# GRU cells of a graph layer computed with features on partitions, in 64x64 quarters of TensorE

## What was changed

A unit is now four slots instead of a group's two, and there are 8 units. Features lie on partitions: partitions 0 to 63 hold the edge cell and 64 to 127 the node cell, the free axis holds 512 nodes (two halves of 256). The weights are the stationary operand, as 64x64 float32 blocks, and sums and states stream past them 256 columns at a time; the four matmuls of one `cells_mm` use four different quarters of the array and two PSUM banks. There is no bias matmul: ACT adds the gate and candidate biases, and a DVE operation adds that of the hidden part. The states are turned once into HT by PE and copied by DMA into HD for the subtraction. `to_rows` turns a unit's new states back with four matmuls that also add the two cells, and `new_rows` scales them by the diagonal, adds them to x and takes the moments. The order of slots follows the units.

```diff
-            def cells_x(g):
-                par = g % 2
-                for b in range(2):
-                    s = 2 * g + b
-                    bank = 6 - 2 * par + b
-                    mm(ps[:, bank, :], ones[0:PARTS, :], bias_rows[:, :], True)
-                    mm(ps[:, bank, 0:NODE_IN], X1[:, s * P:(s + 1) * P], gru_w[:, :])
...
-                    last = mm(ps[:, bank, NODE_RZ:WA], Y[rows, at:at + P], gate_w[rows, :], False, True)
...
+            def cells_mm(u, bank, at, e_in, n_in, e_w, n_w, first):
+
+                b, k = divmod(u, 2)
+                cols = slice(b * BANK + k * W2, b * BANK + (k + 1) * W2)
+                for c in range(2):
+                    rows = slice(c * F, (c + 1) * F)
+                    mm(ps[0:F, bank + c, at:at + W2], cell_w[rows, e_w:e_w + F], e_in[rows, cols], first)
+                    last = mm(ps[F:P, bank + c, at:at + W2], cell_w[rows, n_w:n_w + F], n_in[rows, cols], first)
+                return last
+
+            def gates_state(u):
+                cells_mm(u, Q, 0, HT, HT, WHE, WHN, True)
+                cells_mm(u, Q, W2, HT, HT, WHE + F, WHN + F, False)
+
+            def gates_in(u):
+                cells_mm(u, Q, 0, X, Y, WIE, GAT, False)
+                cells_mm(u, Q, W2, X, Y, WIE + F, GAT + F, False).then_inc(gru_pe, 1)
+
+            def hidden(u):
+                cells_mm(u, Q + 2, W2, HT, HT, WHE + RZ, WHN + RZ, True)
+
+            def inputs(u):
+                cells_mm(u, Q + 2, 0, X, Y, WIE + RZ, GAT + RZ, False).then_inc(gru_pe, 1)
...
+                pe.wait_ge(gru_a, (u - 1) * GA + 2)
+                gates_state(u)
+                gates_in(u)
+                pe.wait_ge(gru_v, (u - 1) * GV + 6)
+                hidden(u)
+                inputs(u)
+
+            def to_rows(u):
+
+                pe.wait_ge(gru_v, u * GV + 5)
+                for n in range(4):
+                    last = mm(ps[:, Q + 3, n * F:(n + 1) * F], dd_t[:, n * P:(n + 1) * P], both[:, :], True, True)
+                last.then_inc(rows_out, 1)
...
+            for u in range(UNITS):
+                pe.wait_ge(gru_p, GP * (2 * u + 1))
...
+                decayed(u, 0)
+                if u + 1 < UNITS:
+                    to_rows(u + 1)
+                if u + 2 < UNITS:
+                    cells(u + 2)
+                decayed(u, 1)
+                pe.wait_ge(gru_p, GP * (2 * u + 2))
+                decayed(u, 2)
+                decayed(u, 3)
...
+                act.activation(r, A_r, ACT.Sigmoid, bias=cell_b[:, 0:1]).then_inc(gru_a, 1)
+                act.activation(z, A_z, ACT.Sigmoid, bias=cell_b[:, 1:2]).then_inc(gru_a, 1)
...
+                act.activation(nn, nn, ACT.Tanh, bias=cell_b[:, 2:3]).then_inc(gru_a, 1)
...
+            def candidates(u):
+
+                dve.wait_ge(gru_pe, 2 * u + 2)
+                dve.wait_ge(gru_a, u * GA + 1)
+                dve.scalar_tensor_tensor(out=nn, in0=A_hid, scalar=cell_b[:, 5:6], in1=r, op0=ALU.add, op1=ALU.mult)\
+                    .then_inc(gru_v, 1)
+                dve.wait_ge(gru_v, u * GV + 1)
+                dve.tensor_tensor(nn, nn, A_in, ALU.add).then_inc(gru_v, 1)
+
+            def states(u):
...
+                dve.tensor_tensor(dd, HD[b % 2][:, :, k * W2:(k + 1) * W2], nn, ALU.subtract).then_inc(gru_v, 1)
...
+            def new_rows(u):
+                dve.wait_ge(rows_out, u + 1)
...
+                dve.tensor_tensor(rows_t, A_rows, scale, ALU.mult).then_inc(gru_v, 1)
...
+                dve.tensor_tensor(x1, x1, rows_t, ALU.add).then_inc(gru_v, 1)
...
+            mix(2)
+            mix(3)
+            code(6)
+            code(7)
+            weigh(3)
+            new_rows(0)
```

More of the change, by code:

```diff
@@ L51 @@
 TO_MARK = 2.26786
-GV, GA, GP = 12, 2, 10
+GV, GA, GP = 15, 3, 10
 ATT_EXP = 6
+UNITS = S // 4
+W2 = BANK // 2
+WIE, WHE, GAT, WHN = (n * G for n in range(4))
 def fast_layers(nc, outer, run_flag, run_ready, stored, adj, adj_diag, x, WT, a2, wie, wie_neg, whe, win, whn, bie, bhe, bin_, bhn, w1, b1, out):
@@ L96, in fast_layers @@
         consts_t = sb("consts_t", [P, 4, 2], F32)
[L97 to L101, removed]
+        r_t = sb("r_t", [P, BANK], F32)
+        z_t = sb("z_t", [P, BANK], F32)
+        nn_t = sb("nn_t", [P, BANK], F32)
+        dd_t = sb("dd_t", [P, BANK], F32)
+        moments = sb("moments", [P, 4, 6], F32)
+        mean_var = sb("mean_var", [P, 4, 2], F32)
         rs_nm = sb("rs_nm", [P, 2, 2], F32)
@@ L113, in fast_layers @@
         win_s = signs[0:F, (S - 15) * N + 1024:(S - 15) * N + 1024 + 4 * G].bitcast(F32)
-        X1 = tiles[:, 0:N]
-        X1_slots = X1.rearrange("p (s n) -> p s n", n=P)
-        Y = tiles[:, N:N + TW]
+        h = h_all[:, :].rearrange("p (s f) -> p s f", f=F)
+        X, Y, HT = (tiles[:, n * TW:(n + 1) * TW] for n in range(3))
+        HD = [tiles[:, 3 * TW + n * 2 * BANK:3 * TW + (n + 1) * 2 * BANK].rearrange("p (a n) -> p a n", a=2) for n in range(2)]
         WH = tiles[:, 0:N // 2]
@@ L123, in fast_layers, with by_chunk @@
         pairs = signs[:, :].bitcast(U16)
[L125 to L128, removed]
+        def by_chunk(t):
+            return t[:, :].rearrange("p (a n) -> p a n", a=2)
+        r, z, nn, dd = (by_chunk(t) for t in (r_t, z_t, nn_t, dd_t))
+        A_r, A_z = (ps[:, Q:Q + 2, n * W2:(n + 1) * W2] for n in range(2))
+        A_in, A_hid = (ps[:, Q + 2:Q + 4, n * W2:(n + 1) * W2] for n in range(2))
+        A_rows = ps[:, Q + 3, 0:W2].rearrange("p (a c f) -> p a c f", a=2, f=F)
+        rows_t = nn_t[:, 0:W2].rearrange("p (a c f) -> p a c f", a=2, f=F)
         c_eps, c_half, c_scale, c_neg = (consts_t[:, n, :] for n in range(4))
@@ L137, in fast_layers @@
             weighed weighed_v weights_used bias_added wh_out wh_out_v projected final degrees flag_step
             excess_sum lane_coded stripped restored counted own_marked""".split()
[L139 to L144, removed]
+        (both_step, diag_loaded, w_loaded, cell_w_loaded, bias_loaded, consts, bias_step, room_clear, prep,
+         rstd_step, h_ready, own_step, small_w, small_w_out, signs_kept, masks_used, tiles_used, staged, moved,
+         moved_y, turned, turned_a, turned_v, counted_a, scores, att, att_exp, att_final, spread, mixed, behind,
+         room_ready, gru_pe, gru_v, gru_a, gru_p, rows_out, marked, coded, room_step, weighed, weighed_v,
+         weights_used, bias_added, wh_out, wh_out_v, projected, final, degrees, flag_step, excess_sum, lane_coded,
+         stripped, restored, counted, own_marked) = map(sem, names)
@@ L145, in fast_layers, with unit_slots, half_at @@
         x_loaded = [sem(f"x_loaded{c}") for c in range(2)]
+        states_loaded = [sem(f"states_loaded{n}") for n in range(2)]
         tile_loaded = [sem(f"tile_loaded{u}") for u in range(RING)]
-        N_CONST = 18
+        N_CONST = 19
+        def unit_slots(u):
+            at = u // 2 * 2 * BC + u % 2 * 2
+            return at, at + 1, at + BC, at + BC + 1
+        order = [s for u in range(UNITS) for s in unit_slots(u)]
+        def half_at(m):
+            return order[m // 2] * 2 + m % 2
@@ L150, in fast_layers @@
         places = [counts[:, 0:TW].bitcast(I16), counts[:, TW:N].bitcast(I16),
-                  tiles[:, N + TW:N + TW + TW // 2].bitcast(I16), tiles[:, N + TW + TW // 2:2 * N].bitcast(I16)]
-        places += [signs[:, s * N:(s + 1) * N].bitcast(I16) for s in range(3)]
+                  h_all[:, 0:TW // 2].bitcast(I16), h_all[:, TW // 2:TW].bitcast(I16)]
+        places += [signs[:, s * N:(s + 1) * N].bitcast(I16) for s in order[0:3]]
         DEPTH = len(places)
@@ L178, in _ @@
                     sp.dma_start(diag[:, :], adj_diag).then_inc(diag_loaded, 16)
-            for n, b in enumerate((bie, bhe, bin_, bhn)):
-                sp.dma_start(bias_in[:, n * G:(n + 1) * G], b.rearrange("(a n) -> a n", a=1)).then_inc(bias_loaded, 16)
+            for rows, at, b in ((slice(0, F), 0, bie), (slice(0, F), 3, bhe), (slice(F, P), 0, bin_), (slice(F, P), 3, bhn)):
+                sp.dma_start(cell_b[rows, at:at + 3], b.rearrange("(c p) -> p c", p=F),
+                             allow_slow_non_contiguous=True).then_inc(bias_loaded, 16)
             sp.wait_ge(consts, N_CONST)
[L183 to L187, removed]
+            for rows in (slice(0, F), slice(F, P)):
+                for at, w in ((WIE, wie), (WHE, whe), (WHN, whn)):
+                    sp.dma_start(cell_w[rows, at:at + G], w).then_inc(cell_w_loaded, 16)
+            for dst, src in ((w1_s[0:F, 0:F], w1), (w1_s[F:P, F:2 * F], w1), (bias_1[:, :], bass.AP(tensor=b1.tensor, offset=0, ap=[[0, P], [1, F]]))):
+                sp.dma_start(dst, src).then_inc(cell_w_loaded, 16)
             with sp.Fori(1, S // 2) as it:
@@ L197, in _ @@
             for b in range(Q):
-                sp.wait_ge(moved, b + 1)
-                sp.dma_start(X1[0:F, chunk(2 * b + 1)], X1[F:P, chunk(2 * b)]).then_inc(shifted, 16)
+                if b < 2:
+                    sp.wait_ge(turned_v, b + 1)
```

(231 more changed lines are left out.)

159 lines of the change are left out of this document (54 added, 105 removed).

## What the kernel has to compute

```python
def gru_cell(x, h, w_ih, w_hh, b_ih, b_hh):
    gi = x @ w_ih.T + b_ih;  gh = h @ w_hh.T + b_hh
    ir, iz, inn = split(gi, 3);  hr, hz, hn = split(gh, 3)
    r = sigmoid(ir + hr);  z = sigmoid(iz + hz)
    n = tanh(inn + r * hn)
    return (1.0 - z) * n + z * h

h = relu(layernorm(x))                                     # layer 0
edge_output = gru_cell([(A > 0) @ h, (A < 0) @ h], h, ..._e)
node_output = gru_cell(gat(h, A, A), h, ..._n)             # A: adj without its diagonal
x = x + diag(adj) * (edge_output + node_output)

h = relu(layernorm(x))                                     # layer 1
support = h @ weight
rank = cumsum(adj != 0, axis=1);  deg = rank[:, -1:];  k = minimum(deg, 100)
pos = rank - (deg - k)
w = (adj != 0) * where(pos > 0, 0.5 ** (k - pos), 0)
x = x + w @ support + bias
```

## The kernel as it stood

| | |
|---|---|
| median of 3 runs | 385.26 us |
| the profiled execution: its time, and the span in the profile | 383.46 us, 381.6 us |
| TensorE matmul (PE), busy | 356.0 us, 93% |
| VectorE (DVE), busy | 282.0 us, 74% |
| ScalarE (ACT), busy | 259.4 us, 68% |
| GpSimd (POOL), busy | 191.5 us, 50% |
| the chain that ended last, share of PE | 83% |
| granted TensorE clock, share of full speed | 0.984 |

### Its profile

One profiled execution on the slowest core, in us unless ns is written; L12 is line 12 of the kernel. 1 busy time (PEld: TensorE's weight loads), 2 busy tenths in 40 slices (PEclk: granted clock), 3 DMA queues, 4 the chain that ended last, 5 costly groups with the idle time before them and its releaser, 6 DMA issues.

```text
span 381.6 us, 6968 instructions
## 1 busy us (share of the span) xinstructions
PE 356.0 (93%) x2412; PEld 182.1 (48%) x2414; DVE 282.0 (74%) x701; ACT 259.4 (68%) x268; POOL 191.5 (50%) x386
## 2 busy tenths in 40 slices
PE   2899999999999999999999895989999999999891
PEld 0455555555555555555557462444444444444460
DVE  2578777777777777777777577699988878888831
ACT  4658787768766768667668974758776677777600
POOL 6374555443644335443410017497666666566850
PEclk9999999999999999999999997999999999999997
DMA  7999998999999999999932000000000000000003
GB/s 284 363 420 378 346 362 345 363 352 352 343 343 361 349 357 338 343 351 359 343 145 57 0 2 0 2 1 0 3 0 2 2 2 0 2 0 2 0 2 117
DMA packets 11621, 70.52 MB, mean 185 GB/s; under 512 B 2103, under 2 KB 2494, under 8 KB 3390
## 3 DMA queue, kind: packets, MB, share of 16 engines
q1 hardware_dynamic: 11576, 70.03, 49.2%
q10 hardware_dynamic: 6, 0.00, 0.0%
HBM read 68.46 MB, written 1.05 MB: 182 GB/s over the span
## 4 chain that ended last, share of the span: by engine, by line
PE 83%; DVE 8%; issue 2%; ACT 2%; POOL 1%; DMA 1%; SPq 0%; ACTq 0%; DVEq 0%
PE ps L750 83%; DVE signs L610 2%; DMA tiles<-in_adj 1%; ACT counts L400 1%; DVE xs L680 1%; DVE dd_t L674 1%; DVE dd_t L672 1%; DVE signs L618 1%; DVE dd_t L670 1%; DVE rz_t L676 0%; DVE tiles L653 0%; ACT room_t L388 0%; DVE counts L618 0%; DVE moments L684 0%; DVE mean_var L690 0%
## 5 line engine op out<-in xcount | busy, mean ns | idle before, releaser
L348 ACT ACTIVATE signs<-tiles 128x2048 fp8e4<-128x2048 f32 x64 | 121.8, 1904 | 45.0 <-DVE tiles L549 39.5
L750 PE MATMUL ps<-signs,stage_b 128*64 128x512 fp8e4 (+1 forms) x1092 | 132.9, 380 | 2.2 <-DVE signs L618 2.2
L750 PE MATMUL ps<-tiles,h 128*64 128x512 f32 x512 | 124.2, 600 | 8.0 <-DVE tiles L549 6.9
L750 PEld LDWEIGHTS ps<-signs,stage_b 128*64 128x64 bf16 x1092 | 73.7, 110 | 72.1 <-issue 35.4
L750 PEld LDWEIGHTS ps<-tiles,h 128*64 128x64 f32 x512 | 44.3, 138 | 48.9 <-issue 42.0
L498 DVE TENSOR_SCALAR signs<-signs 128x1024 uint16<-128x1024 uint16 x64 | 28.0, 438 | 38.1 <-PE ps L750 37.8
L247 POOL TENSOR_TENSOR stage_b<-h,ones 128x64 bf16<-128x64 f32 x32 | 16.4, 512 | 77.0 <-PE ps L750 73.1
L513 DVE TENSOR_TENSOR signs<-room_t,signs 128x1024 uint16<-128x1024 uint16 x64 | 47.0, 735 | 0.0
L400 ACT ACTIVATE signs<-signs,flag_off 128x2048 int16<-128x2048 uint8 x20 | 39.6, 1993 | 6.6 <-DVE tiles L618 5.0
L610 DVE TENSOR_TENSOR signs<-room_t,signs 128x1024 uint16<-128x1024 uint16 x64 | 42.5, 699 | 1.8 <-ACT room_t L388 1.7
L298 POOL TENSOR_TENSOR rs_nm<-mean_var,consts_t 128x2 f32<-128x2 f32 x16 | 9.4, 589 | 51.9 <-DVE mean_var L690 51.9
(11 more groups left out here) (125 smaller groups left out, 418.5 us busy)
## 6 DMA issues: line engine op xcount, KB each, us to landing
tiles<-in_adj SPq DMA_DIRECT2D x64, 1024.0 KB, 5.2
out<-xs SPq DMA_DIRECT2D x4, 256.0 KB, 2.0
xs<-in_x SPq DMA_DIRECT2D x1, 960.0 KB, 7.4
tiles<-tiles SPq DMA_DIRECT2D x4, 128.0 KB, 2.4
xs<-in_x SPq DMA_DIRECT2D x1, 64.0 KB, 2.1
signs<-in_win SPq DMA_DIRECT2D x1, 48.0 KB, 3.9
gru_w<-in_wie SPq DMA_DIRECT2D x1, 32.0 KB, 9.2
gru_w<-in_whe SPq DMA_DIRECT2D x1, 32.0 KB, 8.7
```

The costliest lines, as they stand in the source:

```text
L348: act.activation(signs[:, it * (2 * N) + u * TW:it * (2 * N) + (u + 1) * TW].bitcast(FP8), tiles[:, u * TW:(u + 1) * TW], ACT.Sign, accum_ ...
L750: return pe.matmul(dst, lhsT, rhs, start=start, stop=stop, skip_group_check=True)
```

## Forecast, written ahead of the run

TensorE was taken to bound the kernel. Some 12 us saved over the loop's units, about 5 us lost at the start and 5 to 10 us returned from 250 to 270 us led to 368 us, range 358 to 382.

## Measured

Change in run time: -4.8%.

The changed kernel takes 366.99 us (median of 4 runs, 366.14 to 367.96) beside 385.07 us for the kernel before on the same chip: a ratio of 0.9516, 95% interval 0.9467 to 0.9565. Ratios here leave out runs that took over 1.5% longer than the fastest run of the same kernel. The profiled execution has a span of 364.0 us, 17.6 less than before.

A forecast was written before the change was run, and what follows sets the result against it.

The forecast's parts named there:

- TensorE sets the pace: From 290 to 310 us TensorE is busy all 20.00 us, VectorE 17.11, ScalarE 15.80; cheaper cells there shorten the time.
- If four quarters run at once: In a unit's cells, 48 float32 records take 3.0 us; with to_rows at 0.9 a unit costs TensorE 14.3 us, 2.9 less.
- The price of 62 ns a record: For the cells' records, taken from the nearest row: 30 float32 records, each with its own load, in 1.86 us.
- The strongest way to the other side: Quarters differing in rows don't overlap: cells 5 us and more a unit, about 391 us; slower by over 1% had 0.09.
- ScalarE and VectorE come so close: In the loop, ScalarE's 13.8 and VectorE's 14.5 us a unit cause waits: 15 to 15.5 us a unit, some 12 saved.
- The stretch from 250 to 270 us: VectorE is busy 19.41 of 20 us there; wide operations replace many narrow ones, which returns 5 to 10 us.
- The first decay starts about 5 us later: At the start, the first unit's rows stand on VectorE behind two mixes, two codes and a weighing: about 5 us later.

## Review

### Why the prediction was right, and where it was not

The main cause is shown: in the second stage TensorE sets the pace, and the change takes 3.1 of the 17.36 us between the starts of two units of four slots. The cells' matmuls of a unit run in 2.75 us because all four 64x64 quarters of the array are used in turn. With the same matmuls ordered one quarter after the other they took 5.49 us, with two quarters in turn 3.66 us, and the distance between two units followed to the hundredth: 17.01 and 15.18 instead of 14.27 us.

- *TensorE sets the pace (from 290 to 310 us it was busy all 20.00 us), so cells that cost less there move the end: right.* It held on both sides of the change. Taking only the bias matmul out of the kernel before made a group's cells 0.83 us shorter and the distance between groups as well, 7.84 instead of 8.68 us; the time fell by 10.5 us, though in the traces the loop gave only 8.2 of 10.8, as TensorE then waited 2.6 us more for VectorE and lost clock behind one of these waits. Leaving the node cell out of VectorE's work on candidates and states there left that distance as it was and gave about 3 us (0.8%).
- *If four quarters run at once, a unit's cells take 3.0 us and turning rows back 0.9, 14.3 us in all: right,* with 2.75, 1.04 and 14.27 measured. The price of 62 ns a record came from the spread weights, 30 float32 records with a weight load each in 1.86 us. That it came so near to the 57 ns measured was partly luck: those records move 128 columns past 128x64 weights, in two halves of the array in turn, and the cells' records 256 columns past 64x64 weights, in four quarters in turn. The kernel before had 17.36 us for four slots, not 17.2; its decay matmuls took 10.6 and not 10.4. The Trainium skill, in TensorEngine Tiling (Array Packing), Key Properties, says that different tiles can execute weight loads and matmuls in parallel. The runs agree, with 114, 76 and 57 ns a record for one, two and four quarters in turn.
- *The strongest way to the other side, that quarters which differ in rows don't overlap: it did not come.* Two quarters of the same columns and different rows in turn took 3.66 us, no more than two of the same rows. But most of its consequence was seen where no quarters overlap: with one quarter after the other the cells took 5.49 us, and the distance of 17.0 us between units leaves 0.3 of the 3.1 us.
- *ScalarE and VectorE come so close that their waits make 15 to 15.5 us of a unit and only some 12 us are saved: wrong.* The estimate of their work was near (VectorE 12.8 to 14.5 us a unit in the trace, forecast 14.5; ScalarE 12.2 to 13.6, forecast 13.8). But work close to the pace is not a wait: inside the loop TensorE waited for neither. Three units in a row took 14.27 us each. What stretched the later ones to 14.4 and 14.65 us was an engine that the prediction did not name, GpSimd, whose normalization of a pair of slots took about 7.2 us, 14.4 a unit; with its last three steps shortened every unit was 14.27 us apart and the kernel took 363.76 us instead of 366.99. The loop saved 22.7 us.
- *The stretch from 250 to 270 us, where VectorE was busy 19.41 of 20, gets shorter by 5 to 10 us: mis-sized.* The same line of the profile said that TensorE was busy 18.49 us there, so at most 1.5 us could be won; in the whole loop it had waited 3.3 us for VectorE. After the change it waited none there, but 2.5 us for GpSimd.
- *The first decay starts about 5 us later: right,* 239.10 instead of 233.86. The reason, first rows that lie on VectorE behind two mixes, two codes and a weighing, is 2.0 of the 5.2 us: the rows were turned back by 228.99, and VectorE took them up at 230.99, behind the codes and the weighing. The mixes cost nothing, as they ran while TensorE turned the rows; they are not new either, though the diff ahead of the prediction marks them so. Turning itself, which the kernel before did not have, is 1.4 us. New states end at 227.54 instead of 226.31, 1.2 us later, and the rest, from the new rows to the normalized ones, is 0.6 us longer.

The terms that missed, too little from the loop and too much from the stretch around 260 us, had opposite signs, and that they nearly cancel is luck. With 12 us from the loop, 5 to 10 from that stretch and 5 lost at the start the sum is 12 to 17 us; the forecast took its upper end. The measured change, 18.1 us, is 22.7 from the loop less 5.2 at the start, and little else.

### What to carry to other kernels

When one engine has no gap in a stretch, price a change by that engine's records and let engines that are merely nearly full cost nothing until a wait for them appears; but go through every engine for its work per unit, also the one with the most room before. Matmuls on 64 rows by 64 columns of the array paid here when neighbouring ones went to different quarters: the order in the program decides a factor of two. Before restructuring a product to get rid of a helper matmul, take the helper out alone and time it: here the kernel before without its bias matmul was 10.5 us faster, against 18 for the whole change.

### What the hardware showed

- Overlap of quarters is graded and the same in both directions: 114 ns a float32 record of 256 columns with one quarter for several calls running, 76 ns with two in turn (same rows or same columns), 57 ns with four. Why two give a third and not a half is open; no run separates the weight load from the streaming.
- A TensorE that its records call fully busy ran at the lower of its two clock levels. With one quarter after the other, behind a wait of 3.0 us and the turning of rows, the clock was 0.50 (1.2 GHz) for the cells of a whole unit, 10.5 us long, and back at full only in the decay matmuls that followed. Behind another wait of 2.7 us the same happened to the next unit's cells, 10.4 us long. From then on, with no such wait ahead, the same cells took 5.49 us at full clock. In the changed kernel, behind the same wait of 3.0 us, it was below full in the first of these stretches (0.57) and back in the second. Stretches of the one-quarter order, then of the changed kernel (us of the stretch, busy us of PE, PEld, DVE, ACT and POOL, clock, DMA share, GB/s):

```profile
228.00:232.00 4.00, 4.00 (x16) 2.34 (x16) 3.93 (x13) 1.95 (x2) 0.20 (x1) 0.50 0.00 0
232.00:236.00 4.00, 4.00 (x26) 2.54 (x26) 1.28 (x3) 0.37 (x1) 3.60 (x8) 0.50 0.00 0
236.00:240.00 4.00, 4.00 (x28) 1.84 (x22) 1.57 (x3) 3.26 (x4) 3.55 (x9) 0.73 0.01 4
```

```profile
228.00:232.00 4.00, 4.00 (x39) 2.70 (x42) 3.93 (x8) 1.95 (x2) 0.00 (x0) 0.57 0.00 0
232.00:236.00 4.00, 1.07 (x20) 0.43 (x12) 3.97 (x13) 4.00 (x4) 3.12 (x7) 1.00 0.00 0
```

  The Trainium skill, in TensorE: Matmul & The Clock Gate, Part 1, says that the slow level is the default and that activity releases it. The drop behind the waits agrees; the 10.5 us show that an engine can look busy in its records and still not get the full clock. The first 24 decay matmuls ran below full clock too, 4.04 us in the changed kernel and 5.27 before, instead of 2.6 for 24 at full clock.
- A matmul of a few rows cost more than its own record: with the 3-row bias matmul of 0.31 us gone, the 128-row float32 matmul behind it fell from 0.95 to 0.85 us.
